# Finishing the last head pair in two halves, and the denominators' logarithms two steps later

### Which function is being tuned?

```python
xn = _layernorm(x)                       # x: (8, 2048, 1024)
qkv = (xn @ w_qkv)                       # 16 heads of 64
q = pi * _rotate(q, cos, sin) + (1.0 - pi) * q    # half of the heads rotate
scores = einsum('bhqd,bhkd->bhqk', q, k) * dh ** (-0.5) + decay + causal
attn = softmax(scores, axis=-1)
s = einsum('bhqk,bhkd->bhqd', attn, v)... @ w_o
gate = softmax(xt @ gate_w.T)            # 8 experts, rank 16
g = _silu(xt @ weight.T + (gate-weighted lora) / 16)
return x + s * g
```

### Which lines change?

The last pair's columns 0 to 255 (tiles 12 and 13) are complete after step 317. The last two steps now accumulate into psS instead of psO, so that the first half of psO can be normalized during them; the second half is copied and added to what psS got. Tile 15's "w" products stay in their psF banks and the last two pairs' products accumulate onto them, so tile 15 needs one product and one sum a half instead of two and two. The closing units of tiles 12 to 14 go to free banks of psS. Five of the eight closing sums are on GpSimd, three on VectorE. For all pairs whose inverse is ScalarE's, the logarithm moves from step t = 1 to t = 3, the exp(-ln) from 3 to 5 (from 1 to 3 in the first chunk) and the normalization from 4 to 6 (3 stays 3 in the first chunk).

```diff
+FINAL = ((12, 0), (12, 1), (13, 0), (13, 1), (15, 0), (15, 1), (14, 0), (14, 1))
+FINAL_POOL = ((12, 0), (12, 1), (13, 0), (15, 0), (14, 0))
...
+PIECES_BY[-2:] = [UNIT_END[-1]] * 2
+PIECES_BY[-4:-2] = [UNIT_END[-3]] * 2
...
# TensorE, attend
+            home = psS if s >= NSTEP - 2 else psO
...
-                    mm = tensor.matmul(psO[64 * k:64 * k + 64, 512 * bank + pre:512 * bank + 512],
+                    mm = tensor.matmul(home[64 * k:64 * k + 64, 512 * bank + pre:512 * bank + 512],
...
-                                       start=(t == 0), stop=(t == 4 * c + 3))
+                                       start=(t == 0 or s == NSTEP - 2),
+                                   stop=(t == 4 * c + 3 or s == NSTEP - 3))
...
# TensorE, after the last step
-        for _ in fill:
-            pass
+        tensor.wait_ge(a_exp, NSTEP)
+        for n, (i, k) in enumerate(FINAL):
+            if n == 0:
+                tensor.wait_ge(v_last, 1)
+            if n == 4:
+                tensor.wait_ge(v_last, 2)
+            if n in (2, 3):
+                tensor.wait_ge(v_fin, n - 1)
+            if n >= 6:
+                tensor.wait_ge(v_fin, n - 3)
+            for p in range(NPAIR - 2, NPAIR):
+                q = 3 * 4096 + p * 512 + (i % 4) * 128
+                lo = p * D + 512 * k
+                mm = halves(final_bank(i, k), QO[:, q:q + 128], wo[:, lo:lo + 512],
+                            p == NPAIR - 2 and i < NT - 1, p == NPAIR - 1)
+            mm.then_inc(pe_fin, 1)
...
# ScalarE
+        def last_inverse_den(half):
+
+            lo = 512 + 256 * half
+            den = oc[:, lo:lo + 256]
+            src = den
+            if half == 0:
+                scalar.wait_ge(pe_av, NSTEP - 2)
+                scalar.wait_ge(v_norm, NPAIR * NC - 1)
+                src = psO[:, lo:lo + 256]
+            else:
+                scalar.wait_ge(v_lsum, 3)
+            scalar.activation(den, src, AF.Ln, bias=zeroc[:, 0:1],
+                              scale=1.0).then_inc(a_lden, 1)
+            scalar.wait_ge(a_lden, half + 1)
+            scalar.activation(den, den, AF.Exp, bias=zeroc[:, 0:1], scale=-1.0).then_inc(a_last, 1)
...
-            if t == 1 and s > 1 and not reciprocal_on_dve(NPAIR * c + p - 1):
+            if t == 3 and s > 3 and not reciprocal_on_dve(NPAIR * c + p - 1):
                 log_den(NPAIR * c + p - 1)
-            if t == (3 if c else 1) and s > 3 and not reciprocal_on_dve(NPAIR * c + p - 1):
+            if t == (5 if c else 3) and s > 3 and not reciprocal_on_dve(NPAIR * c + p - 1):
                 inverse_den(NPAIR * c + p - 1)
...
+            if s == NSTEP - 7:
+                scalar.activation(gst[:, 3:4], onec[:], AF.Ln, bias=zeroc[:, 0:1], scale=1.0)
...
# VectorE
-            if t == (NORM_T if reciprocal_on_dve(NPAIR * c + p - 1) else 4 if c else 3) and s > 3:
+            if t == (NORM_T if reciprocal_on_dve(NPAIR * c + p - 1) else 6 if c else 3) and s > 3:
                 normalize(NPAIR * c + p - 1)
...
+        last_copy(0)
+        last_copy(1)
+        normalize_last(0)
+        last_sum(1)
+        last_sum(0)
+        final_product(0)
+        final_product(1)
+        normalize_last(1)
+        final_product(2)
+        final_product(3)
+        final_sum(3)
+        final_product(4)
+        final_product(5)
+        final_sum(5)
+        final_product(6)
+        final_product(7)
+        final_sum(7)
```

More of the change, by code:

```diff
@@ L146, in out_units @@
         yield "w", j, 1
-    for j in range(12, NT):
-        yield "o", j, 0
-        yield "o", j, 1
+FINAL = ((12, 0), (12, 1), (13, 0), (13, 1), (15, 0), (15, 1), (14, 0), (14, 1))
+FINAL_POOL = ((12, 0), (12, 1), (13, 0), (15, 0), (14, 0))
 def all_units():
@@ L159 @@
 UNIT_AT = {u: n for n, u in enumerate(all_units())}
-UNIT_END = list(np.cumsum([2 if u[0] == "o" and u[1] >= 12 else PIECES[u[0]] for u in all_units()]))
+UNIT_END = list(np.cumsum([PIECES[u[0]] for u in all_units()]))
 PROLOGUE = 8 * 8
@@ L339, in part_buf, with final_bank @@
         return xnT[:, lo:lo + 2048].bitcast(F32)
+    def final_bank(i, k):
+        if i == 15:
+            lo = 512 * (UNIT_AT["w", i, k] % 2)
+            return psF[:, lo:lo + 512]
+        return psS[:, 1024 + 512 * k:1536 + 512 * k]
     def v_weights(t, p, k):
@@ L386, in build @@
     v_rec = sem("v_rec")
+    v_last = sem("v_last")
+    v_fin = sem("v_fin")
+    v_lsum = sem("v_lsum")
+    a_last = sem("a_last")
+    a_lden = sem("a_lden")
+    pe_fin = sem("pe_fin")
     a_den = sem("a_den")
@@ L472, in filler @@
                         tensor.wait_ge(d_wo, 16)
-                    pairs = range(NPAIR)
-                    if i >= 12:
-                        pairs = range(NPAIR - 2) if kind == "w" else range(NPAIR - 2, NPAIR)
+                    pairs = range(NPAIR - 2) if kind == "w" else range(NPAIR)
                     tensor.wait_ge(v_norm, NPAIR * (i // 4) + pairs[-1] + 1)
@@ L480, in filler @@
                         mm = halves(out, QO[:, q:q + 128], wo[:, lo:lo + 512],
-                                    p == pairs[0], p == pairs[-1])
+                                    p == pairs[0], p == pairs[-1] and i < NT - 1)
                         if p == pairs[-1]:
@@ L600, in sigmoids @@
                     yield
+        def last_inverse_den(half):
[12 more added lines that the diff above has]
+            scalar.activation(den, den, AF.Exp, bias=zeroc[:, 0:1], scale=-1.0).then_inc(a_last, 1)
         def log_den(m):
             den = oc[:, 512:1024]
[L604 to L611, removed]
+            scalar.wait_ge(v_oc, 2 * m + 2)
+            scalar.activation(den, den, AF.Ln, bias=zeroc[:, 0:1], scale=1.0).then_inc(a_den, 1)
         def inverse_den(m):
@@ L641, in scalar_program @@
                 handled += 1
[L642 to L646, removed]
+            if s == NSTEP - 7:
+                scalar.activation(gst[:, 3:4], onec[:], AF.Ln, bias=zeroc[:, 0:1], scale=1.0)
+        for half in range(2):
+            last_inverse_den(half)
+        for n, (i, k) in enumerate(u for u in FINAL if u not in FINAL_POOL):
+            scalar.wait_ge(v_out, 24 + n + 1)
+            scalar.dma_start(y_t[i][:, 512 * k:512 * k + 512],
+                             part_buf(i)[:, 512 * k:512 * k + 512]).then_inc(d_st[i % 2], 16)
     def vector_program(vector):
@@ L753, in evict @@
                 part = part_buf(i)[:, 512 * k:512 * k + 512]
[L754 to L764, removed]
+                vector.wait_ge(v_ff, 2 * i + k + 1)
+                vector.tensor_tensor(src, src, u, ALU.mult).then_inc(v_wm, 1)
+                vector.wait_ge(v_wm, 2 * (i - 12) + k + 1)
+                vector.wait_ge(d_part[i - 12], 16)
+                vector.tensor_tensor(part, src, part, ALU.add).then_inc(v_fill, 1)
             else:
@@ L819, in normalize, with normalize_last, last_copy, last_sum @@
                 vector.wait_ge(a_rec, a_recs(m))
[L820 to L824, removed]
-                                 ALU.mult).then_inc(v_norm, 1)
+            vector.tensor_tensor(QO[:, lo:lo + 512], oc[:, 0:512], oc[:, 512:1024],
+                                 ALU.mult).then_inc(v_norm, 1)
+        def normalize_last(half):
+            lo = 3 * 4096 + 7 * 512 + 256 * half
+            vector.wait_ge(a_last, half + 1)
+            if half == 1:
+                vector.wait_ge(v_lsum, 4)
+            vector.tensor_tensor(QO[:, lo:lo + 256], (oc if half else psO)[:, 256 * half:256 * half + 256],
+                                 oc[:, 512 + 256 * half:768 + 256 * half],
+                                 ALU.mult).then_inc(v_last, 1)
+        def last_copy(bank):
+            lo = 512 * bank + 256
+            vector.wait_ge(pe_av, NSTEP - 2)
+            if bank == 1:
+                vector.wait_ge(a_lden, 1)
+            vector.tensor_copy(oc[:, lo:lo + 256], psO[:, lo:lo + 256]).then_inc(v_lsum, 1)
+        def last_sum(bank):
+            lo = 512 * bank + 256
+            vector.wait_ge(v_lsum, 2)
+            vector.wait_ge(pe_av, NSTEP)
+            vector.tensor_tensor(oc[:, lo:lo + 256], psS[:, lo:lo + 256], oc[:, lo:lo + 256],
+                                 ALU.add).then_inc(v_lsum, 1)
+        def final_product(n):
+            i, k = FINAL[n]
+            u = ff_buf(i)[:, 512 * k:512 * k + 512]
+            vector.wait_ge(v_ff, 2 * i + k + 1)
+            vector.wait_ge(pe_fin, n + 1)
+            vector.tensor_tensor(u, final_bank(i, k), u, ALU.mult).then_inc(v_fin, 1)
+        def final_sum(n):
+            i, k = FINAL[n]
+            u = ff_buf(i)[:, 512 * k:512 * k + 512]
+            part = part_buf(i)[:, 512 * k:512 * k + 512]
+            vector.wait_ge(v_fin, n + 1)
+            vector.wait_ge(d_part[i - 12], 16)
+            vector.tensor_tensor(part, u, part, ALU.add).then_inc(v_out, 1)
         todo = list(all_units())
@@ L840, in vector_program @@
                 statistics(NORM_AT[s])
-            while handled < UNITS_BY[s]:
```

(11 more changed lines are left out.)

### What does the profiler show before the change?

One profiled execution on the slowest core, in us unless ns is written; L12 is line 12 of the kernel. 1 busy time (PEld: TensorE's weight loads), 2 busy tenths in 40 slices (PEclk: granted clock), 3 DMA queues, 4 the chain that ended last, 5 costly groups with the idle time before them and its releaser, 6 DMA issues.

```text
span 644.3 us, 14693 instructions; the slowest of 8 cores (640.5 to 644.3 us)
## 1 busy us (share of the span) xinstructions
PE 566.7 (88%) x5152; PEld 264.8 (41%) x5152; DVE 359.1 (56%) x680; ACT 368.5 (57%) x458; POOL 68.6 (11%) x153
## 2 busy tenths in 40 slices
PE   1878888798989899989988998999999999997793
PEld 0444444344434344434443444444444444443341
DVE  6558689865665533253353226565665856564555
ACT  2222422345658667868777787665756766575440
POOL 3100100010000110001010000001000000000004
PEclk9998999989979999999999999999999999999897
DMA  8999702330101000005107011222222252110003
GB/s 178 163 215 182 174 18 50 70 95 2 33 12 24 17 2 2 1 2 99 34 3 134 2 34 38 70 69 68 73 82 68 77 208 87 50 36 6 0 3 131
DMA packets 27434, 42.01 MB, mean 65 GB/s; under 512 B 16722, under 2 KB 16850, under 8 KB 26852
## 3 DMA queue, kind: packets, MB, share of 16 engines
q1 hardware_dynamic: 24880, 29.63, 15.7%
q0 software_dynamic: 2016, 11.03, 10.4%
q10 hardware_dynamic: 468, 0.42, 0.2%
HBM read 40.03 MB, written 8.39 MB: 75 GB/s over the span
## 4 chain that ended last, share of the span: by engine, by line
PE 64%; DVE 14%; issue 11%; ACT 6%; DMA 2%; DVEq 1%; ACTq 0%; SPq 0%
PE psF L412 36%; PE psO L530 14%; PE psS L505 10%; ACT P L628 5%; PE psS L511 4%; DVE rot L720 2%; DVE rot L725 2%; DVE oc L807 2%; DVE oc L806 1%; DMA QO<-x 1%; PE psF L413 1%; DMA tgT<-tg 1%; DVE VA L699 1%; DVE wv L749 1%; DVE oc L812 1%
## 5 line engine op out<-in xcount | busy, mean ns | idle before, releaser
L628 ACT ACTIVATE P<-psS,biasc 128x1024 bf16<-128x1024 f32 (+1 forms) x320 | 298.6, 981 | 108.0 <-PE psS L505 54.4
L412 PE MATMUL psF<-xnT,wqk 128*64 128x512 bf16 x512 | 129.8, 396 | 7.3 <-DVE QO L721 2.5
L505 PE MATMUL psS<-QO,KT 64*128 64x512 bf16 (+3 forms) x640 | 105.7, 353 | 28.4 <-ACT P L628 26.4
L413 PE MATMUL psF<-xnT,wqk 128*64 128x512 bf16 x512 | 130.0, 396 | 0.0
L530 PE MATMUL psO<-P,VA 128*64 128x512 bf16 (+3 forms) x640 | 113.2, 352 | 1.1 <-DVE oc L806 1.1
L530 PE MATMUL psO<-P,ones 128*64 128x512 bf16 (+3 forms) x640 | 111.2, 352 | 0.6 <-DVE oc L807 0.6
L900 POOL TENSOR_SCALAR_AFFINE_SELECT P<-P 128x256 bf16<-128x256 bf16 x128 | 51.5, 412 | 536.3 <-ACT P L628 536.2
L412 PEld LDWEIGHTS psF<-xnT,wqk 128*64 128x64 bf16 x512 | 52.0, 113 | 67.3 <-issue 33.1
L505 PEld LDWEIGHTS psS<-QO,KT 64*128 64x128 bf16 x640 | 29.8, 93 | 105.8 <-issue 97.8
L412 PE MATMUL psF<-wqk,xnT 128*64 128x512 bf16 x256 | 65.5, 382 | 5.8 <-DVE wv L749 3.8
L412 PE MATMUL psF<-wqk,QO 128*64 128x512 bf16 x256 | 65.5, 392 | 3.7 <-DVE QO L824 2.7
(11 more groups left out here) (94 smaller groups left out, 668.0 us busy)
## 6 DMA issues: line engine op xcount, KB each, us to landing
wv<-x SPq DMA_DIRECT2D x12, 512.0 KB, 3.8
y<-wv SPq DMA_DIRECT2D x24, 256.0 KB, 2.1
QO<-x SPq DMA_DIRECT2D x8, 512.0 KB, 7.2
KT<-x SPq DMA_DIRECT2D x8, 512.0 KB, 6.8
wqk<-w_qk POOLq DMA_DIRECT2D x8, 512.0 KB, 23.5
wv<-w_v POOLq DMA_DIRECT2D x2, 1024.0 KB, 26.1
wqk<-w_ffT POOLq DMA_DIRECT2D x1, 2048.0 KB, 14.8
wqk<-w_o POOLq DMA_DIRECT2D x1, 2048.0 KB, 15.2
```

Of the source, the lines that this page charges most:

```text
L412: tensor.matmul(out[0:64, :], weights[:, 0:64], moving, start=start, stop=stop)
L413: return tensor.matmul(out[64:128, :], weights[:, 64:128], moving, start=start, stop=stop)
L505: mm = tensor.matmul(psS[:, lo + pre:lo + 512], KT[rows, kt:kt + 128], QO[rows, q + pre:q + 512], start=True, stop=not decay)
L628: scalar.activation(dst[:, :, pre:512], src[:, :, pre:512], AF.Exp, bias=biasc[:, 0:1], scale=0.125).then_inc(a_exp, 1)
```

### How fast was the old version?

| | before |
|---|---|
| median of 3 runs | 644.77 us (643.95 to 685.53) |
| profiled execution | 645.85 us, span of its slowest core 644.3 us |
| TensorE matmul busy | 566.7 us, 88% |
| VectorE busy | 359.1 us, 56% |
| ScalarE busy | 368.5 us, 57% |
| GpSimd busy | 68.6 us, 11% |
| busy on TensorE, 626.0 to 644.3 us | 8.07 of 18.3 us, granted clock 0.81 |

### What was expected?

The prediction took TensorE as fed until 628.0 us, then a tail relay that VectorE would bound after the change. From 644.8 us it took 3 for the tail and 3 for the pair boundaries: 638.8 us, range 635 to 643.

### Faster or slower?

New time over old: 0.9748, so faster.

The changed kernel takes 628.36 us (median of 4 runs, 627.97 to 629.96). The kernel before, measured beside it, took 645.37 us as the median of 4 runs (643.95 to 685.53). The 685.53 was a slow execution with a lower clock on some cores, as a few executions of these kernels are, and all ratios leave such executions out. The ratio is 0.9748, 95% interval 0.972 to 0.9777, which is 16.2 us (14.4 to 18.1) of the 644.8 that the kernel before took. Forecast were 6 us, and the time is outside the range of 635 to 643 us.

A forecast was written before the change was run, and what follows sets the result against it.

The forecast's parts named there:

- both places: The tail and the pair boundaries, where the change acts; their gains, 3 us each, were to add.
- the boundary term: Pair boundaries: the 66.2 us ScalarE idles before 23 logarithms should vanish, winning 3 us of TensorE's waits for exponentials.
- the tail: After the last attention product at about 628.0 us: 9.5 to 10.5 us instead of 13.0, a gain of say 3.
- The start of the closing units: In the tail, TensorE starts the eight closing units at 628.0 us instead of 630.65.
- The relay: Serial work after the last attention product, with VectorE as the bound: 9.5 to 10.5 us instead of 13.0.
- the half-width normalization: In the tail, one half normalization on VectorE, taken as 0.45 us.
- the three sums: In the tail, three VectorE sums beside GpSimd, taken as 0.7 to 1.3 us.
- the sum: VectorE's tail total: two half-width sums, eight products, one half normalization, three sums and some gaps, 9.5 to 10.5 us.
- The products: In the tail, eight products on VectorE, taken as 0.65 us each.
- The way to the other side: First chunk: VectorE waits some 1.5 us for the inverse in each of 8 pairs; 12 us lost against 6 gained, 651 us.

### Why was the prediction wrong?

**The main cause.** ScalarE executes in program order. At t = 1 of each pair stood the logarithm of the previous pair's denominators, which has to wait until VectorE has copied them out of psO, and the exponentials of t = 2 and 3 stood behind it. In one pair looked at closely (chunk 1, pair 4) these started 4.20 us after the pair's first exponentials, and 2.29 us after them with the change; 1.45 us of the difference is the logarithm's wait. TensorE, which may overwrite a bank of scores only when its exponential is done, waited 0.61 us for the one of t = 3. With the logarithm alone moved to t = 3 the kernel took 629.52 us against 645.32, a ratio of 0.9759: all of the schedule's gain. With only the inverse and the normalization moved it took 645.49 us, no change. With the logarithm at t = 2 the ratio was 0.9799, 13.0 us: most of the gain comes as soon as one exponential stands ahead of it. What was missing lay in four pairs of sixteen, and in just these the logarithm still waited 1.3 to 2.6 us.

**Right: both places gain, and they add.** The new tail alone took 643.03 us (ratio 0.9967), the schedule alone 629.67 (ratio 0.9764); 2.1 and 15.2 us make 17.3, and the whole change measured 16.2 (14.4 to 18.1).

**Wrong: the size of the boundary term.** The prediction took some 14 us of TensorE's waits for exponentials as all that could be won at the pair boundaries, and a fifth to a half of that as the gain, 3 us. The 14 us stand in no row as such; the trace before has 8.2 us of these waits in chunk 0, 13.0 in chunks 1 and 2, and 5.2 in chunk 3. The new schedule alone measured 15.2 us (13.7 to 16.7). Three things were missed.
- The share. In chunks 1 and 2, the only ones where the moved logarithm held up TensorE, it waited 13.0 us for exponentials in 21 waits; 4.2 us in 8 waits are left. Two thirds, 8.8 us, went. No row spoke for a fifth to a half; the fraction was a guess. The timeline of a single pair already had the pattern (a logarithm held up 1.45 us, then 0.61 us of waiting on TensorE), and there were 23 such logarithms with 66.2 us of ScalarE's idle time in front of them.
- The clock. On every core before, TensorE's granted clock fell to 1.2 GHz near 180 us, in the third pair of chunk 1, after a stretch with 4.76 us busy of 6.9. On core 5 the pair's matmuls took 13.98 us of busy time with the fall and 10.86 without, 3.1 us for the same work. With the new schedule in just the three pairs up to there, the fall was gone on all cores and the kernel 6.2 us faster. (Four cores had the low clock for 6.8 us, as core 5, and four for 3.4; chunks 1 and 2 gained 15.6 to 15.8 us on the former and 14.6 to 14.7 on the latter.) The row of waits can't show this loss; the page's row of granted clock has it, as a 7 in the slice from 177 to 193 us, and it was passed over.
- The restart. A wait's recorded length leaves out how the stream drains and fills: the recorded matmul of 512 columns lasts 0.38 us, but in an unbroken stream a piece starts every 0.215. In chunk 1, pair 4 idle time fell by 0.68 us and the pair by 0.93. In fourteen of the sixteen pairs of chunks 1 and 2 the pair shortened by 0.18 to 0.25 us more than its idle time did (core 5; the other two are the one with the clock's fall and one that did not change). In chunks 1 and 2 the gain on core 5 was 15.7 us; 9.6 is idle time, 3.1 the clock, and 3.0 is this rest. That it is the draining and filling is a reading of the trace; no run isolates it. The Trainium skill, Perfetto Trace Analysis, section Identifying the Most-Contended Engine, calls matmul busy time a poor measure of how close TensorE is to its limit, because matmuls are pipelined. The trace agrees: 88% busy before hid these 6 us.

**Half right: the tail.** Forecast were 9.5 to 10.5 us from the last attention product to VectorE's last sum, against 13, and a gain of 3 us. The start of the closing units came as forecast, at once, and VectorE then was the bound, as forecast. The relay took 11.36 us and the gain was 1.7 in the traces of core 5; with the new tail alone the kernel gained 2.1 us (1.4 to 3.0). VectorE's operations beside GpSimd's sums were under-sized: the half-width normalization took 1.25 us in place of 0.45, and the three sums 1.53, 1.25 and 1.25 where 0.7 to 1.3 stood in the sum. The products, which read one operand from PSUM, took 1.28 us for two, as forecast, beside the same GpSimd sums. The Trainium skill, GPSIMD Engine Reference, section 8. Key points, says that GpSimd shares its SBUF interfaces with VectorE and contends with VectorE instructions that have two SBUF inputs. Beside the sums the trace agrees: what has two SBUF inputs is slow (a normalization of twice the width takes 0.68 to 0.69 us with GpSimd idle), and what has one is not. Beside GpSimd's masks of the diagonal blocks it shows little of it: full-width normalizations that overlap them took 0.68 to 0.88 us, and one that lay under a mask for 90% of its time took 0.69. No run here took GpSimd's sums away, so this is a reading of the trace and not an experiment.

**The way to the other side did not come.** In the first chunk, where logarithm, inverse and normalization fall into one step, VectorE was feared to hold back evictions. The first chunk's eight pairs took 106.1 us before and after (core 5).

### What carries over to other kernels?

On an engine that works in order, ask of every instruction that waits for another engine what stands behind it: here a side task placed before its input was ready delayed what feeds the bottleneck, and two steps later it was free. Idle time in front of such an instruction is not yet a loss: in the first chunk ScalarE's fell from 35.7 to 15.8 us, TensorE's waits stayed, and nothing was gained. To size the loss, do not take a small fraction of the bottleneck's recorded waits by default: look at one period of the timeline, count which waits follow the late instruction, add about 0.2 us, as measured here, for each stop that goes, and look whether the granted clock falls near clusters of such waits.

### What was not expected of the hardware?

TensorE's clock fell after idle time in pieces. In the pair where it fell near 180 us no single recorded wait was over 1.0 us (on core 5 0.91 and 0.19 us for VectorE and 0.98 for an exponential up to the fall, 0.40 after it), yet the clock went to 1.2 GHz for 3.4 to 6.8 us on all 8 cores, in the kernel before and in the one where only the inverse and the normalization were moved. Removing 3.4 us of idle time in three pairs removed it on all cores. Such idle time does not always bring the fall: in the kernel with the new tail alone, whose pairs have the same waits, seven cores had it and one did not, and that core's span was 634.1 us against 639.2 to 641.7. What made the difference stays open. And 1.44 us of ScalarE's work, logarithm and inverse together between exponentials two steps later, cost nothing that could be measured.
